# Graph layer kernel: setup loads split over three queues, clears cut to the padded rows, first gathers taken from the whole index table, setup products and tables reordered

**Profile.** The page is one execution under the profiler, slowest core; times in us unless marked ns, Lnnn a source line. Parts: engine busy times, 40 slices in busy tenths (PEclk is TensorE's granted clock), DMA queues, the critical chain, the costliest instruction groups (busy, mean ns, idle before and its releaser), DMA issues.

```text
span 1720.7 us, 57801 instructions
## 1 busy us (share of the span) xinstructions
PE 1064.2 (62%) x16281; PEld 862.5 (50%) x16281; DVE 1278.6 (74%) x3957; ACT 895.2 (52%) x2769; POOL 1231.8 (72%) x1243
## 2 busy tenths in 40 slices
PE   0556778777777778965550445454445548977775
PEld 0334667666566677854440444444444548752121
DVE  2447999998989999989991445455555559968998
ACT  0187676666666643358882333333333332348885
POOL 0777777777777507877776777777777755878886
PEclk9967888888888899989995666677666679989998
DMA  1224555555545443347772444444444444324443
GB/s 56 43 55 112 123 126 122 123 123 123 123 118 121 109 117 95 101 134 256 255 253 63 105 99 107 110 103 104 107 107 103 105 97 111 100 76 141 155 152 127
DMA packets 278230, 204.70 MB, mean 119 GB/s; under 512 B 94470, under 2 KB 246461, under 8 KB 278142
## 3 DMA queue, kind: packets, MB, share of 16 engines
q1 hardware_dynamic: 238078, 167.51, 34.0%
q0 software_dynamic: 25088, 25.74, 8.7%
q10 hardware_dynamic: 14976, 10.39, 2.3%
HBM read 125.39 MB, written 77.73 MB: 118 GB/s over the span
## 4 chain that ended last, share of the span: by engine, by line
POOL 28%; DVE 26%; issue 25%; PE 8%; ACT 4%; DVEq 4%; SPq 3%; DMA 2%; POOLq 1%; ACTq 0%
POOL work L570 21%; POOL work L520 4%; PE bank L1170 4%; DVE work L1098 3%; DVE work L1054 3%; DVE work L976 2%; POOL acc L311 2%; DVEq L306 2%; DVE onehot L941 2%; DVE work L1103 2%; DVE work L1059 2%; DVE work L1113 2%; DVE onehot L920 1%; DVE work L987 1%; DVE work L977 1%
## 5 line engine op out<-in xcount | busy, mean ns | idle before, releaser
L1170 PE MATMUL bank<-steprow,onehot 128*128 128x65 bf16 (+1 forms) x14208 | 587.4, 207 | 318.8 <-DVE onehot L920 295.8
L1170 PEld LDWEIGHTS bank<-steprow,onehot 128*128 128x128 bf16 x14208 | 558.3, 107 | 348.0 <-DVE acc L311 188.6
L520 POOL DMA_INDIRECT work<-in_x,idx_now x392 | 423.0, 1079 | 168.0 <-issue 112.0
L570 POOL DMA_INDIRECT work<-hs_dram,idx_now x392 | 379.3, 968 | 123.7 <-issue 119.2
L747 ACT ACTIVATE work<-work,ewe 128x64 f32<-128x64 f32 x392 | 98.9, 335 | 310.0 <-DMA work<-hs_dram,idx_now 310.0
L311 POOL TENSOR_TENSOR acc<-acc,work 128x260 f32 (+1 forms) x208 | 168.7, 811 | 120.7 <-ACT work L686 87.1
L920 DVE TENSOR_SCALAR onehot<-node_of,rel 128x512 bf16<-128x512 bf16 x768 | 252.9, 371 | 0.0
L948 DVE TENSOR_TENSOR work<-work 128x520 f32<-128x520 f32 x98 | 67.6, 690 | 226.9 <-ACT work L623 226.8
L311 DVE TENSOR_TENSOR acc<-acc,bank 128x260 f32 (+1 forms) x384 | 161.0, 419 | 62.4 <-issue 51.7
L941 DVE TENSOR_SCALAR onehot<-node_of,rel 128x512 bf16<-128x512 bf16 x416 | 202.6, 564 | 1.8 <-PE bank L1170 1.1
L686 ACT ACTIVATE work<-bank 128x260 f32<-128x260 f32 (+1 forms) x208 | 78.2, 386 | 158.6 <-PE bank L1170 141.2
(11 more groups left out here) (198 smaller groups left out, 1842.6 us busy)
## 6 DMA issues: line engine op xcount, KB each, us to landing
steprow<-rows_dram SPq DMA_DIRECT2D x488, 97.5 KB, 2.0
rows_dram<-work SPq DMA_DIRECT2D x98, 390.0 KB, 3.6
x_dram<-work SPq DMA_DIRECT2D x49, 256.0 KB, 2.9
hs_dram<-work SPq DMA_DIRECT2D x49, 256.0 KB, 3.1
work<-x_dram SPq DMA_DIRECT2D x49, 256.0 KB, 2.8
work<-in_ef SPq DMA_DIRECT2D x97, 128.0 KB
work<-in_x SPq DMA_DIRECT2D x48, 256.0 KB, 2.9
out<-work SPq DMA_DIRECT2D x48, 256.0 KB, 2.9
```

Source lines behind the costliest of these rows:

```text
L520: nc.gpsimd.indirect_dma_start(g1[u][:, o:o + D], None, x[:, :], bass.IndirectOffsetOnAxis(ap=idx_now[u][:, n:n + 1], axis=0)).then_inc(s_ ...
L570: nc.gpsimd.indirect_dma_start(g3[u][:, n * D:(n + 1) * D], None, hs_d[:, :], bass.IndirectOffsetOnAxis(ap=idx_now[u][:, n:n + 1], axis=0) ...
L1170: last = T.matmul(u[:, q, 0:cols], onehot[:, n, t, q * P:(q + 1) * P], steprow[:, 4 * v + n, t, part, 0:cols], start=(t == 0 and part == 0 ...
```

**Starting point.**

- time, median of 3 runs: 1717.68 us (1714.69 to 1718.47)
- the profiled execution: 1722.49 us, span 1720.7 us
- busy: VectorE, GpSimd, TensorE, ScalarE: 74%, 72%, 62%, 52%
- chain that ended last, by engine: POOL 28%, DVE 26%, issue 25%, PE 8%
- six clears of 98x512, one after the other: 0.48 us each
- loads of the index arrays, issued on SyncE's queue: from 5.00 us; `srci` has arrived at 12.37 us
- 0 to 75 us: busy: DVE 26.75, POOL 25.47, PE 20.18, ACT 1.30 us
- 250 to 350 us: busy: DVE 94.92, POOL 78.10, PE 77.93, ACT 68.53 us

**Reference program.**

```python
def layer0(x, ef, src, dst, W, b):
    m = x[src] + ef
    seg_max = segment_max(m, dst)            # 0 where a node has no edge
    ex = exp(m - seg_max[dst])
    a = ex / maximum(segment_sum(ex, dst)[dst], 1e-38)
    return relu(segment_sum(m * a, dst) @ W.T + b) + x

def layer1(x, src, dst, ew, W, bias, prelu_w):
    src, dst, ew = with_self_loops(src, dst, ew)      # weight 1
    deg = segment_sum(ew, dst)
    dinv = where(deg > 0, rsqrt(maximum(deg, 1e-12)), 0)
    out = segment_sum((x @ W.T)[src] * (dinv[src] * ew * dinv[dst])[:, None], dst) + bias
    return where(out > 0, out, prelu_w * out)

x = layernorm(x + layer0(x, ef, src, dst, W0, b0))
x = layernorm(x + layer1(x, src, dst, ew, W1, bias, prelu_w))
```

**Patch.** SyncE keeps the loads of `kept`, of the sources, of the setup constants and of the flags; ScalarE's queue takes the destinations, the next destinations, the edge weights and the weight matrices; GpSimd's queue takes the three small loads `fpi` and `n0i`. The loads wait for `pads`, which comes after the clears of the padded rows alone. The gathers of chunks 0 to 3 read their offsets from the index table `idx`; the later ones still from `idx_now`. `spread` is written by ScalarE. TensorE does the small products with `before` and `crs` ahead of the turning of destinations and weights, and VectorE does the work that hangs on them first, and the other tables while the step products run. Removed lines that only stand elsewhere now, and further lines that only moved, are cut.

```diff
             rest = v[base + full * BLK:min(E, base + HB * BLK)] if full < HB else None
             return full, main, rest
 
+        def load_blocks(eng, nm, v, lo, s):
+            for h in range(2):
+                full, main, rest = blocks_of(v, h, lo)
+                eng.dma_start(nat[nm][0:full, h * BLK:(h + 1) * BLK], main).then_inc(S[s], 16)
+                if rest is not None:
+                    n = rest.shape[0]
+                    eng.dma_start(nat[nm][full:full + 1, h * BLK:h * BLK + n],
+                                  rest.rearrange("(a n) -> a n", a=1)).then_inc(S[s], 16)
+
         def win_view(a, b):
 
             return a[bass.ds(b * WB * WIN, WB * WIN), :].rearrange("(w p q) f -> p w (q f)", p=P, q=Q)
...
         def _(sp):
 
             sp.dma_start(kept[:, :], kept_d).then_inc(S["consts_d"], 16)
-            sp.dma_start(setc, setup_d).then_inc(S["consts_d"], 16)
             sp.wait_ge(S["pads"], 1)
-            for nm, v, lo, s in (("srci", src, 0, "nat_s"), ("dsti", dst, 0, "nat_d"), ("nxti", dst, 1, "nat_d"),
-                                 ("ew", ew, 0, "nat_w")):
-                for h in range(2):
-                    full, main, rest = blocks_of(v, h, lo)
-                    sp.dma_start(nat[nm][0:full, h * BLK:(h + 1) * BLK], main).then_inc(S[s], 16)
-                    if rest is not None:
-                        n = rest.shape[0]
-                        sp.dma_start(nat[nm][full:full + 1, h * BLK:h * BLK + n],
-                                     rest.rearrange("(a n) -> a n", a=1)).then_inc(S[s], 16)
+            load_blocks(sp, "srci", src, 0, "nat_s")
+            sp.dma_start(setc, setup_d).then_inc(S["setup_d"], 16)
             rows97 = 2 * CHUNKS - 1
             r = E - rows97 * COLS
             sp.dma_start(curi[0:rows97, :], dst[0:rows97 * COLS].rearrange("(a n) -> a n", n=COLS)).then_inc(S["flags_d"], 16)
...
             sp.dma_start(prei[rows97:rows97 + 1, 0:r],
                          dst[rows97 * COLS - 1:E - 1].rearrange("(a n) -> a n", a=1)).then_inc(S["flags_d"], 16)
 
...
 
             def load_idx(c, u, table):
 
...
 
             def first_idx(c, u, i):
 
-                if isinstance(c, int) and c == 0:
-                    sp.wait_ge(S["sources"], 1)
                 if not first(c, 4):
                     sp.wait_ge(S["tr"], c - 3)
-                load_idx(c, u, idx)
+                    load_idx(c, u, idx)
 
             def load_ef(c, u, i):
 
...
 
         @block.gpsimd
         def _(pool):
+            pool.wait_ge(S["pads"], 1)
+            pool.dma_start(fpi[1:HB, 0:1], dst[BLK - 1:BLK - 1 + (HB - 1) * BLK].rearrange("(a n) -> a n", n=BLK)[:, 0:1], allow_slow_non_contiguous=True).then_inc(S["misc_d"], 16)
+            pool.dma_start(fpi[0:HB, 1:2], dst.rearrange("(a n) -> a n", n=1)[HALF - 1:HALF + (HB - 1) * BLK:BLK, :], allow_slow_non_contiguous=True).then_inc(S["misc_d"], 16)
+            pool.dma_start(n0i, dst[HALF - 1:HALF].rearrange("(a n) -> a n", a=1).broadcast_to([P, 1])).then_inc(S["misc_d"], 16)
+
             def gather1(c, u, i):
 
-                pool.wait_ge(s_idx[u], 16 * (i + 1))
-                if not first(c, 4):
+                table, n0 = (idx, 8 * c) if first(c, 4) else (idx_now[u], 0)
+                if first(c, 4):
+                    pool.wait_ge(S["sources"], 1)
+                else:
+                    pool.wait_ge(s_idx[u], 16 * i)
                     pool.wait_ge(S["tr"], c - 3)
                 held(pool)
                 for h in range(2):
...
                             n, o = (2 * h + b) * 2 + t, ((2 * b + t) * 2 + h) * D
                             nc.gpsimd.indirect_dma_start(
                                 g1[u][:, o:o + D], None, x[:, :],
-                                bass.IndirectOffsetOnAxis(ap=idx_now[u][:, n:n + 1], axis=0)).then_inc(s_gath[u], 16)
+                                bass.IndirectOffsetOnAxis(ap=table[:, n0 + n:n0 + n + 1], axis=0)).then_inc(s_gath[u], 16)
             staged(pool, (0, gather1, 4))
 
...
             def gather3(c, u, i):
 
-                pool.wait_ge(s_idx[u], 16 * (uses(u, 4) + i + 1))
+                pool.wait_ge(s_idx[u], 16 * (uses(u, 4) + i))
                 held(pool)
                 for n in range(8):
...
 
         @block.scalar
         def _(act):
+            act.wait_ge(S["pads"], 1)
+            load_blocks(act, "dsti", dst, 0, "nat_d")
+            load_blocks(act, "nxti", dst, 1, "nat_d")
+            load_blocks(act, "ew", ew, 0, "nat_w")
+            for t, d in ((w0, w0t), (w1, w1t)):
+                for h in range(2):
+                    act.dma_start(t[h * D:(h + 1) * D, h * D:(h + 1) * D], d).then_inc(S["weights_d"], 16)
...
+            act.wait_ge(S["consts_d"], 16)
+            for h in range(2):
+                last = nc.scalar.activation(spread[:, :, h * D:(h + 1) * D],
+                                            ident[0:2 * CHUNKS, h * CHUNKS:(h + 1) * CHUNKS].unsqueeze(2).broadcast_to([2 * CHUNKS, CHUNKS, D]), ACT.Copy)
+            last.then_inc(S["spread_ready"], 1)
             act.wait_ge(S["tables"], 1)
             act.wait_ge(S["weights_d"], 16 * 7)
             nc.scalar.preload_act_table_set("natural_log_exp_and_others")
...
 
             V = nc.vector
 
-            V.memset(nat["srci"], 0)
-            V.memset(nat["dsti"], PAD_NODE)
-            V.memset(nat["nxti"], PAD_NODE + 1)
-            V.memset(nat["ew"], 0.0)
-            V.memset(curi, PAD_NODE)
-            V.memset(prei, -1)
+            last_row = slice(96, HB)
+            V.memset(nat["srci"][last_row, BLK:], 0)
+            V.memset(nat["dsti"][last_row, BLK:], PAD_NODE)
+            V.memset(nat["nxti"][last_row, BLK:], PAD_NODE + 1)
+            V.memset(nat["ew"][last_row, BLK:], 0.0)
+            V.memset(curi[last_row, :], PAD_NODE)
+            V.memset(prei[last_row, :], -1)
+            V.memset(prei[0:1, 0:1], -1)
             V.memset(fpi, 0)
             V.memset(w0[:, :], 0.0)
-            V.memset(w1[:, :], 0.0)
-            V.memset(b0r[:, :], 1.0)
+            V.memset(w1[:, :], 0.0).then_inc(S["pads"], 1)
+            V.memset(b0r[:, D:], 1.0)
             V.memset(one, 1.0)
...
-            dve.wait_ge(S["consts_d"], 32)
-            V.tensor_copy(node_of16[:, :], node_of)
+            V.memset(run_sum[1][:, COLS:], 0.0)
             dve.wait_ge(S["nat_s"], 16 * 3)
             V.tensor_copy(nat["src"], nat["srci"]).then_inc(S["src_ready"], 1)
+            dve.wait_ge(S["consts_d"], 16)
+            V.tensor_scalar(nident[:, :], ident, -1.0, None, ALU.mult)
             dve.wait_ge(S["ppe0"], 1)
             for t in range(2):
                 for h in range(2):
...
                                   bank[2][:, (2 * t + h) * HB:(2 * t + h + 1) * HB].rearrange("p (c b) -> p c b", b=2))
             V.memset(sc[:, 14:15], 0.0).then_inc(S["sources"], 1)
             dve.wait_ge(S["nat_d"], 16 * 6)
-            dve.wait_ge(S["nat_w"], 16 * 3)
-            dve.wait_ge(S["flags_d"], 16 * 5)
-            dve.wait_ge(S["misc_d"], 16 * 3)
             for nm in ("dst", "nxt"):
                 V.tensor_copy(nat[nm], nat[nm + "i"])
-            V.tensor_copy(cur, curi)
-            V.tensor_copy(pre, prei)
+            dve.wait_ge(S["misc_d"], 16 * 3)
             V.tensor_copy(n0, n0i)
-            for h in range(2):
-                V.tensor_copy(spread[:, :, h * D:(h + 1) * D],
-                              ident[0:2 * CHUNKS, h * CHUNKS:(h + 1) * CHUNKS].unsqueeze(2).broadcast_to([2 * CHUNKS, CHUNKS, D]))
-            V.tensor_scalar(nident[:, :], ident, -1.0, None, ALU.mult)
             V.tensor_copy(fwi[:, 0:2], fpi)
             link(V.tensor_copy(fwi[:, 2:4], nat["dsti"].rearrange("p (h j) -> p h j", h=2)[:, :, BLK - 1]))
 
...
             link(V.tensor_copy(fw, fwi))
             link(V.tensor_tensor(cnt, fw[:, 2:4], fw[:, 0:2], ALU.subtract))
             link(V.tensor_scalar(cnt, cnt, 1.0, None, ALU.add))
-
-            link(V.tensor_scalar(crj[:, 0:BLK], nat["dst"][:, BLK:2 * BLK], n0[0:HB, :], 0.0, ALU.is_equal, ALU.add, accum_out=crs))
-
+            V.tensor_scalar(crj[:, 0:BLK], nat["dst"][:, BLK:2 * BLK], n0[0:HB, :], 0.0, ALU.is_equal, ALU.add, accum_out=crs).then_inc(S["cst16"], 1)
+
+            dve.wait_ge(S["flags_d"], 16 * 5)
+            V.tensor_copy(cur, curi)
+            link(V.tensor_copy(pre, prei))
             link(V.tensor_tensor(cur, cur, pre, ALU.is_equal))
             V.tensor_scalar(minus_starts[0:2 * CHUNKS, :], cur, -1.0, -BIG, ALU.add, ALU.mult)
-            V.tensor_scalar(starts[0:2 * CHUNKS, :], cur, -1.0, BIG, ALU.add, ALU.mult).then_inc(S["cst16"], 1)
-            dve.wait_ge(S["ppe1"], 1)
-
-            V.tensor_copy(dste.rearrange("p t h i -> p (t h i)"), bank[0][:, 0:2 * NB])
-            V.tensor_copy(nxte.rearrange("p t h i -> p (t h i)"), bank[1][:, 0:2 * NB])
-            V.tensor_copy(ewe[:, :, :, :].rearrange("p t h i -> p (t h i)"), bank[3][:, 0:2 * NB])
```

(95 more changed lines are left out.)

**After the run.** Run time went down by 1.0%.

The changed kernel takes 1699.3 us (median of 4, 1696.62 to 1704.07) against 1718.08 us (median of 4): 18.8 us less, a ratio of 0.9899 with a 95% interval of 0.9878 to 0.992. Faster, as forecast, but above the range of 1681 to 1698 us.

What follows compares the result with a forecast made beforehand. The prediction took stage 1 as bound by GpSimd's gathers, so their start sets its end: 28 us from the earlier first gather plus some 2 us from smaller stalls at the start gave about 1688 us, between 1681 and 1698.

Steps and rivals of the forecast that it cites:

- what starts the gathers sets the end of the stage: Stage 1: GpSimd's 392 gathers are the bound, with only 14 of 548 us spent waiting for index copies.
- the gain of 28 us from the first gather: Start of stage 1: first gather at 14 us in place of 42.43 us, 28 us earlier, later stages following in order.
- a head start is lost if the tables stay at 72 us: Stage 1: GpSimd can be only four chunks ahead, so early gathers gain nothing unless the tables, ready at 71.71 us, move.
- tables at 39 us: Setup: tables ready near 39 us, 33 us earlier, so the 32 first gathers, 40 us, never wait for a transpose.
- the limit of four chunks: Stage 1: GpSimd's gathers can be only four chunks ahead; with late tables GpSimd would stop at chunk 4.
- GpSimd's own pace: Stage 1 gathers: about 1.08 us each with a pause of 0.31 us ahead, 392 of them over 548 us.
- the early gathers are needed for the early tables: Start of stage 1: gathers and tables both move earlier, first gather to 14 us and tables to near 39 us.
- destinations and flags by about 18 us: Setup loads: VectorE's wait of 20.60 us for them, before 36.27 us, shrinks with three queues; there by about 18 us.
- all loads share one limit: Setup loads, the rival: they finish as late as before, tables near 72 us, 1718 us; chance of within 0.2% 0.03.
- the chain behind the loads: Setup, destinations and flags to tables: from about 18 us, step products at about 27 us, tables near 39 us.

**Why the prediction was right in direction and wrong in size.**

**The main cause.** The kernel became 18.8 us faster because the step tables, on which TensorE's and ScalarE's part of stage 1 waits, came 20.1 us earlier (51.75 in place of 71.84 us). Before and after, GpSimd was so far ahead that it was held early in the stage until work that starts with the tables had come through, so its last gather came a fixed time behind the tables: 518.8 us before and 518.9 us after. The early gathers were needed too: with the early tables but the first gather held back to 39.8 us, only about 9 of the 18.8 us were left.

**Wrong: "what starts the gathers sets the end of the stage".** The prediction read GpSimd as the bound, since in 548 us of gathers it waited only 14 us for index copies, and it took the gain of 28 us from the first gather. The first gather came 25.2 us earlier (17.2 us, where 14 us was forecast), but the last one only 20.0 us, with the tables. The kernel before with only the early gathers took 1718.74 us, the same as before (ratio 0.9988 to 1.0027), and GpSimd's waits grew from 14.0 to 38.9 us: of the 25.9 us won at the front, 24.9 were given back. The prediction did say that a head start is lost if the tables stay at 72 us; it took the loss as gone with tables at 39 us, and they came at 51.75 us.

The 14 us had been read by their sum. Some 8 us of them were GpSimd's usual pause of 0.3 us; the other 6 us were holds at five chunks (7 to 11), all early in the stage, and they show that the gathers were already held and an earlier start alone could win nothing. What held them is the order of SyncE's program: the index copy of chunk 7 stands behind the store of the rows of chunk 0. In the changed kernel the transposes that the limit of four chunks asks for had ended at 80.15 us, the store was issued at 93.05 us, the copy at 93.48 us, and the gather began at 97.92 us. Only in the kernel before with the early gathers alone did the limit of four chunks itself hold GpSimd, for 16.7 us. No run moved the copy ahead of the store, so what that would give is open.

About GpSimd's own pace the prediction was right: less the holds, it took 539 to 544 us from the first gather to the last in all six kernels measured. Where nothing held it, the first gather did set the end: with the first gather held back to 39.8 us the last one came 539.5 us behind it, and with the loads of 97 rows cut into 96 rows and one row, 541.9 us. So the stage ends by the later of two times, about 519 us behind the tables or about 541 us behind the first gather.

**Half right: the early gathers are needed for the early tables.** With the tables at 50.7 us and the first gather held to 39.8 us the kernel took 1708.3 us, 9.0 us more than with both, and 9.1 us less than the kernel before, timed beside it at 1717.45 us. So the early tables with hardly any of the early gathers were worth about 9 us, the early gathers alone nothing, and both together 18.8 us. A lead of the gathers over the tables of 10.9 us is too short, and leads of 22, 29, 35 and 54 us all gave 519 to 521 us from the tables to the last gather. From the two times, 541 - 519, the lead that is enough is about 22 us, an estimate; no lead between 11 and 22 us was tried.

**Wrong: "destinations and flags by about 18 us".** They came at 31.8 us, only 4.5 us earlier, and with them the tables at 51.75 in place of 39 us. This is the term of the forecast that was mis-sized most. The prediction's fear that all loads share one limit, which it named as the way to no gain, was half the truth. Between 11 and 15 us two queues together moved 24 GB/s at a share of 6.6% of the 16 DMA engines, where one queue before had moved 23 GB/s at 6.8%: one engine's worth. With the loads of 97 rows cut into 96 rows and one row, on the same three queues, the first gather came at 12.1 us, the destinations were there at 13.2 us, the tables at 33.7 us, and the kernel took 1680.3 us. With the 97-row loads left whole and all put back on SyncE's queue, destinations right behind the sources, the destinations came at 20.05 us, and the kernel took 1695.8 us, not distinguishable from the change. So the second queue for the large loads gave nothing; the shape of the loads held them.

The Trainium skill states this rule (*DMA: Bandwidth & Descriptors*, "Why a DMA increments its semaphore by 16 and not by 1"): a transfer is spread over the largest number of engines up to 16 that divides the outermost dimension of both its sides, which for 97 rows is one. The trace agrees, with 6.6% and 6.8% of 16 engines. The Trainium skill's rule that spreading DMAs over the issuing engines doesn't help bandwidth (same page, "Rules for kernel authors") agrees with the 1695.8 us on one queue too.

**Right: the chain behind the loads.** The prediction gave 39 - 18 = 21 us from destinations and flags to the tables; it took 19.95 us, where it had been 35.6 us. Those 15.6 us are most of the 20.1 us. Which part of the new order (`spread` on ScalarE, the small products first, the tables filled in during the step products) gives how much was not run apart; the traces show the sum only.

Had the prediction's own times come true, tables at 39 us and the first gather at 14 us, the two measured rules would put the last gather at 558 or 555 us, so about 33 us earlier than before, which would be near 1685 us, inside the forecast range of 1681 to 1698 us; this is an estimate. The start of the gathers alone gave the prediction its 28 us. The measured 18.8 us is what remains with the loads late and the tables at 51.75 us.

**What to carry to other kernels.**

Where one engine works ahead of another, ask from which of two starts the end follows: here the later of 519 us behind the tables and 541 us behind the first gather, and a lead beyond the 22 us or so between them, an estimate, was worth nothing. Do not read an engine's waits by their sum: 14 us in 548 looked like none, but 6 of them were holds at five chunks near the start. See what each long wait stood behind, which here was a store of other rows ahead of it in SyncE's program.

Look at the share of the DMA engines while loads are awaited. Here a steady share near one sixteenth (6.6 to 6.8%) marked transfers that a second queue did not speed up; cutting 97 rows into 96 rows and one did. Order counts as well: the destinations came at 20 us on one queue, placed right behind the sources, and at 31.8 us on three.

**What the hardware showed that was not expected.**

While loads of 97 rows were awaited, all queues together moved 23 to 25 GB/s (11 to 16 us in the changed kernel). An issue took long behind such loads: 12.92 us for one of 0.3 KB on ScalarE's queue, where its like on SyncE's took 3.85 us before. With 96 rows and one, that issue on ScalarE's queue took 0.46 us.

In the profiled executions the last stage on GpSimd (first to last of its scalings) took 161.5 us before and 157.2 us after, though the change does not touch it. That is some of the difference between the spans (25.9 us) and the medians (18.8 us); it was not explained.
